# Both attentions of a gated two-block network with single-precision operands in place of fp16 hi/lo pairs

## The edit

The copies that made hi halves of z, keys, values and probabilities for the attentions now write single precision, the subtractions on VectorE that made the lo halves are gone, and each `mm3` of the two attentions becomes one product of single-precision operands. The z that the routers and the dense experts read is still split (`zT_hi`, `zT_lo`). The bias of the first scores becomes one single-precision product in place of two fp16 ones.

```diff
 # ScalarE
-            def probs0_hi(b):
+            def probs0(b):
                 act.wait_ge(s("pT0_ps"), b + 1)
-                a.copy(pTh[:, b, 0:P], bank[2 + b][:, P:2 * P]).then_inc(s("pT0_hi"), 1)
+                a.copy(pT[:, b, 0:P], bank[2 + b][:, P:2 * P]).then_inc(s("pT0"), 1)
...
-            zT_hi(0, 0)
+            zT_full(0, 0)
...
 # TensorE
             def scores0(b):
-                pe.wait_ge(s("zT_lo"), b + 1)
-                pe.wait_ge(s("kq0_lo"), 1)
-                for k in range(K):
-                    mm3(bank[2 + b][:, k * NC:(k + 1) * NC], zTh[:, b, k * P:(k + 1) * P], zTl[:, b, k * P:(k + 1) * P],
-                        kq0h[:, b * NC:(b + 1) * NC], kq0l[:, b * NC:(b + 1) * NC], start=k == 0, stop=False)
-                pe.wait_ge(s("c0_lo"), 1)
-                mm(bank[2 + b][:, 0:P], ones_row[:, :], c0h[0:1, b], start=False, stop=False, skip_group_check=True)
-                mm(bank[2 + b][:, 0:P], ones_row[:, :], c0l[0:1, b], start=False, stop=True, skip_group_check=True).then_inc(s("s0_ps"), 1)
+                pe.wait_ge(s("zT_full"), b + 1)
+                pe.wait_ge(s("kq0_scaled"), 1)
+                for k in range(K):
+                    mm(bank[2 + b][:, k * NC:(k + 1) * NC], zTf[:, b, k * P:(k + 1) * P], kq0g[:, b * NC:(b + 1) * NC],
+                       start=k == 0, stop=False, skip_group_check=True)
+                pe.wait_ge(s("c0"), 1)
+                mm(bank[2 + b][:, 0:P], ones_row32[:, :], c0[0:1, b], start=False, stop=True, skip_group_check=True).then_inc(s("s0_ps"), 1)
...
             def mix0(b):
-                pe.wait_ge(s("pT0_lo"), b + 1)
-                mm3(bank[b][:, :], pTh[:, b, 0:P], pTl[:, b, 0:P], vo0h[:, b], vo0l[:, b]).then_inc(s("o0_ps"), 1)
+                pe.wait_ge(s("pT0"), b + 1)
+                mm(bank[b][:, :], pT[:, b, 0:P], vo0[:, b], start=True, stop=True).then_inc(s("o0_ps"), 1)
...
             def scores1(q):
...
-                    last = mm3(score_bank[q][:, v * 256:(v + 1) * 256], zTh[:, b, k * P:(k + 1) * P], zTl[:, b, k * P:(k + 1) * P], kq1h[:, b], kq1l[:, b])
+                    last = mm(score_bank[q][:, v * 256:(v + 1) * 256], zTf[:, b, k * P:(k + 1) * P], kq1[:, b], start=True, stop=True)
...
             def mix1(q):
...
-                        last = mm3(out1_ps(q)[:, v * D:(v + 1) * D], pTh[:, q % 2, c:c + P], pTl[:, q % 2, c:c + P],
-                                   vo1h[:, b, g, :], vo1l[:, b, g, :], start=g == 0, stop=g == 1)
+                        last = mm(out1_ps(q)[:, v * D:(v + 1) * D], pT[:, q % 2, c:c + P], vo1[:, b, g, :], start=g == 0, stop=g == 1, skip_group_check=True)
...
 # VectorE, gone: kq0 lo, score bias lo, zT_lo of (0, 0), (0, 1), (2, 0), (2, 1), vo0 lo (4 instructions),
 # probs0_lo (2), kq1 lo, vo1 lo, probs1_lo (4), among them:
-            def probs1_lo(q):
-                dve.wait_ge(s("pT1_hi"), q + 1)
-                v.tensor_tensor(pTl[:, q % 2, :], probs_bank[q][:, :], pTh[:, q % 2, :], ALU.subtract).then_inc(s("pT1_lo"), 1)
```

More of the change, by code:

```diff
@@ L89, in gated_blocks_kernel @@
         zTl = sb("zT_lo", [P, B, N], F16)
+        zTf = sb("zT_full", [P, B, N])
         st = sb("stats", [P, T, 6])
@@ L95, in gated_blocks_kernel @@
         mask4g = sb("mask4g", [P, 4])
-        ones_row = sb("ones_row", [1, P], F16)
         ones_row32 = sb("ones_row32", [1, P])
@@ L108, in gated_blocks_kernel @@
         kq0 = sb("kq0", [D, J])
[L109 to L114, removed]
+        kq0g = sb("kq0_scaled", [D, J])
+        c0 = sb("score_bias", [1, B, 4, NC])
+        vo0 = sb("vo0", [P, B, 4, D])
         lay1 = sb("attn1_weights", [P, 4, 512])
@@ L118, in gated_blocks_kernel @@
         vb1 = sb("v_blocks", [P, C1, B, 2, NC])
[L119 to L122, removed]
+        kq1 = sb("kq1", [D, B, H1 * NC])
+        vo1 = sb("vo1", [P, B, 2, D])
         sd = sb("scores_shifted", [P, 2, 512])
         pr = sb("probs", [P, 2, 512])
-        pTh = sb("probsT_hi", [P, 2, 512], F16)
-        pTl = sb("probsT_lo", [P, 2, 512], F16)
+        pT = sb("probsT", [P, 2, 512])
         mx = sb("row_max", [P, 2, 16])
@@ L312, in _ @@
             pool.memset(nhalf[:, :], -0.5).then_inc(s("nhalf"), 1)
-            pool.memset(ones_row[:, :], 1.0)
             pool.memset(ones_row32[:, :], 1.0)
@@ L402, in zT_hi, with zT_full @@
                 a.copy(zTh[:, b, :], bank[b][:, :]).then_inc(s("zT_hi"), 1)
+            def zT_full(i, b):
+                act.wait_ge(s("zT_ps"), i * B + b + 1)
+                a.copy(zTf[:, b, :], bank[b][:, :]).then_inc(s("zT_full"), 1)
             def w0_hi(i):
@@ L430, in _ @@
             act.wait_ge(s("c0_ps"), 1)
-            a.copy(c0h[:, :, :, :], bank[7][0:1, 256:256 + J].rearrange("p (b j) -> p b j", b=B).unsqueeze(2).to_broadcast([1, B, 4, NC])).then_inc(s("c0_hi"), 1)
+            a.copy(c0[:, :, :, :], bank[7][0:1, 256:256 + J].rearrange("p (b j) -> p b j", b=B).unsqueeze(2).to_broadcast([1, B, 4, NC])).then_inc(s("c0"), 1)
             act.wait_ge(s("mask_gated"), 1)
@@ L434, in _ @@
             for k in range(K):
-                last = a.activation(vo0h[:, :, k, :], bank[6][:, 0:B * D].rearrange("p (b d) -> p b d", b=B), ACT.Copy, scale=mask4g[:, k:k + 1])
-            last.then_inc(s("vo0_hi"), 1)
+                last = a.activation(vo0[:, :, k, :], bank[6][:, 0:B * D].rearrange("p (b d) -> p b d", b=B), ACT.Copy, scale=mask4g[:, k:k + 1])
+            last.then_inc(s("vo0"), 1)
             exp0(0)
             w0_hi(1)
-            zT_hi(0, 1)
-            probs0_hi(0)
+            zT_full(0, 1)
+            probs0(0)
             w0_hi(2)
@@ L451, in _ @@
             zT_hi(1, 0)
-            probs0_hi(1)
+            probs0(1)
             act.wait_ge(s("kq1_ps"), 1)
-            a.copy(kq1h[:, :, :].rearrange("p b (h j) -> p h b j", h=H1), bank[5][:, :].rearrange("p (h b j) -> p h b j", h=H1, b=B)).then_inc(s("kq1_hi"), 1)
+            a.copy(kq1[:, :, :].rearrange("p b (h j) -> p h b j", h=H1), bank[5][:, :].rearrange("p (h b j) -> p h b j", h=H1, b=B)).then_inc(s("kq1"), 1)
             w1_hi(1)
@@ L478, in exp1, with probs1 @@
                 a.activation(pr[:, q % 2, :], sd[:, q % 2, :], ACT.Exp, scale=SC1).then_inc(s("exp1"), 1)
-            def probs1_hi(q):
+            def probs1(q):
                 act.wait_ge(s("pT1_ps"), q + 1)
@@ L483, in probs1_hi @@
                     act.wait_ge(s("o1_ps"), q - 1)
-                a.copy(pTh[:, q % 2, :], probs_bank[q][:, :]).then_inc(s("pT1_hi"), 1)
+                a.copy(pT[:, q % 2, :], probs_bank[q][:, :]).then_inc(s("pT1"), 1)
             def z_hi(b):
@@ L492, in _ @@
             act.wait_ge(s("vo1_ps"), 1)
-            a.activation(vo1h[:, :, :, :].rearrange("p b g d -> p (b g d)"), bank[7][:, :], ACT.Copy, scale=tg[:, 1:2]).then_inc(s("vo1_hi"), 1)
+            a.activation(vo1[:, :, :, :].rearrange("p b g d -> p (b g d)"), bank[7][:, :], ACT.Copy, scale=tg[:, 1:2]).then_inc(s("vo1"), 1)
             w1_hi(5)
@@ L506, in _ @@
                 if u == X + 3:
-                    zT_hi(2, 0)
+                    zT_full(2, 0)
                 if u == X + 5:
@@ L510, in _ @@
             w1_hi(10)
-            probs1_hi(0)
+            probs1(0)
             exp1(1)
@@ L514, in _ @@
             w1_hi(12)
-            probs1_hi(1)
-            zT_hi(2, 1)
+            probs1(1)
+            zT_full(2, 1)
             w1_hi(13)
@@ L521, in _ @@
             zT_hi(3, 0)
-            probs1_hi(2)
+            probs1(2)
             z_hi(0)
@@ L562, in _ @@
                 if t == 2:
-                    probs1_hi(3)
+                    probs1(3)
                 if t == 5:
@@ L641, in mix0 @@
             def mix0(b):
-                pe.wait_ge(s("pT0_lo"), b + 1)
-                mm3(bank[b][:, :], pTh[:, b, 0:P], pTl[:, b, 0:P], vo0h[:, b], vo0l[:, b]).then_inc(s("o0_ps"), 1)
+                pe.wait_ge(s("pT0"), b + 1)
+                mm(bank[b][:, :], pT[:, b, 0:P], vo0[:, b], start=True, stop=True).then_inc(s("o0_ps"), 1)
             turn0(0)
             context1(0)
-            pe.wait_ge(s("vo0_lo"), 1)
+            pe.wait_ge(s("vo0"), 1)
             mix0(0)
@@ L671, in logits @@
             def logits(i, b):
-                pe.wait_ge(s("zT_lo"), i * B + b + 1)
+                pe.wait_ge(s("zT_lo"), i // 2 * B + b + 1)
                 pe.wait_ge(s("router"), 1)
@@ L701, in down0 @@
                 if u == 2:
-                    pe.wait_ge(s("vo1_lo"), 1)
+                    pe.wait_ge(s("vo1"), 1)
                 if u == 1:
-                    pe.wait_ge(s("kq1_lo"), 1)
+                    pe.wait_ge(s("kq1"), 1)
                 for k in range(K):
@@ L713, in scores1 @@
                     pe.wait_ge(s("x3"), 2)
-                pe.wait_ge(s("zT_lo"), 2 * B + b + 1)
+                pe.wait_ge(s("zT_full"), B + b + 1)
                 for v in range(2):
                     k = (q % 2) * 2 + v
```

(29 more changed lines are left out.)

## The program it belongs to

```python
x = x + tanh(g_xattn[0]) * L0_xattn(layernorm(x), ctx)   # 1 head, LN on both sides, queries 2x512, 32 keys per batch, width 128
x = x + tanh(g_ffn[0])   * L0_ffn(layernorm(x))          # 8 experts, top 2, all experts computed densely
x = x + tanh(g_xattn[1]) * L1_xattn(layernorm(x), ctx)   # 8 heads of 64, 32 keys
x = x + tanh(g_ffn[1])   * L1_ffn(layernorm(x))          # 8 experts, top 1, MLP 512, tokens sorted by expert
# attention: softmax(q @ k.T * scale) @ v @ Wo + bo
# x: (2, 512, 128) f32, ctx: (2, 32, 96) f32, all weights f32
```

## Baseline

| | before |
|---|---|
| time, median of 3 | 174.56 us |
| the profiled execution's own time | 175.74 us |
| its span | 174.0 us |
| TensorE matmul busy | 128.0 us (74%) |
| VectorE busy | 131.8 us (76%) |
| ScalarE busy | 73.8 us (42%) |
| GpSimd busy | 84.3 us (48%) |
| chain that ended last, by engine | VectorE 42%, TensorE 39%, ScalarE 6%, DMA 4%, issue 4%, GpSimd 3% |

### Profiler output for the unedited kernel

One profiled execution on the slowest core, in us unless ns is written; L12 is line 12 of the kernel. 1 busy time (PEld: TensorE's weight loads), 2 busy tenths in 40 slices (PEclk: granted clock), 3 DMA queues, 4 the chain that ended last, 5 costly groups with the idle time before them and its releaser, 6 DMA issues.

```text
span 174.0 us, 3571 instructions
## 1 busy us (share of the span) xinstructions
PE 128.0 (74%) x1279; PEld 95.0 (55%) x1279; DVE 131.8 (76%) x408; ACT 73.8 (42%) x177; POOL 84.3 (48%) x79
## 2 busy tenths in 40 slices
PE   0397949993698528923391537879999899999991
PEld 0275736371475416712270434657788687878860
DVE  1788985989547997597979789967979966845552
ACT  3038236494276682363123211533454345343421
POOL 4553543658525394458809429930220799900000
PEclk9999999999569985895558555999999999999999
DMA  5999900000000000000000004724445356465301
GB/s 156 344 433 433 390 8 4 0 0 0 4 2 0 0 0 4 0 2 2 0 0 0 4 0 181 301 121 181 187 157 208 147 222 245 181 237 225 148 0 60
DMA packets 4963, 19.94 MB, mean 115 GB/s; under 512 B 554, under 2 KB 1066, under 8 KB 4434
## 3 DMA queue, kind: packets, MB, share of 16 engines
q1 hardware_dynamic: 4946, 19.72, 28.7%
HBM read 7.66 MB, written 0.52 MB: 47 GB/s over the span
## 4 chain that ended last, share of the span: by engine, by line
DVE 42%; PE 39%; ACT 6%; DMA 4%; issue 4%; POOL 3%; DVEq 0%; SPq 0%; POOLq 0%; ACTq 0%
DVE z L915 10%; PE bank L582 5%; PE bank L583 5%; PE bank L584 5%; PE bank L597 3%; DMA tile_weights<-w_split 3%; DVE stats L900 3%; DVE hidden_lo L1055 2%; DVE hidden_lo L1213 2%; DVE w L236 2%; PE bank L798 2%; PE bank L799 2%; PE bank L829 2%; POOL x_res L359 2%; PE bank L842 2%
## 5 line engine op out<-in xcount | busy, mean ns | idle before, releaser
L236 POOL TENSOR_SCALAR w<-slot_row,pos 128x512 f16<-128x512 f16 (+1 forms) x18 | 26.3, 1480 | 9.3 <-DVE pos L1156 9.3
L359 POOL TENSOR_TENSOR x_res<-x_res,expert_out 128x512 f32<-128x512 f32 x16 | 20.9, 1307 | 17.4 <-ACT expert_out L473 13.9
L1213 DVE SCALAR_TENSOR_TENSOR hidden_lo<-bank,hidden_hi 128x512 f16<-128x512 f32 x22 | 15.1, 688 | 11.8 <-ACT hidden_hi L555 11.7
L555 ACT ACTIVATE hidden_hi<-bank 128x512 f16<-128x512 f32 x22 | 13.1, 597 | 22.5 <-PE bank L817 22.5
L337 POOL TENSOR_TENSOR w_split<-w,w_split 128x512 f16<-128x512 f32 x16 | 18.5, 1177 | 7.6 <-ACT w_split L412 7.6
L915 DVE TENSOR_SCALAR z<-x_res,mean_var,rstd 128x128 f32<-128x128 f32 x32 | 20.2, 702 | 1.4 <-POOL rstd L328 1.4
L597 PE MATMUL bank<-early,z 128*128 128x128 f32 x32 | 8.4, 414 | 16.1 <-DVE z L915 16.0
L582 PE MATMUL bank<-sorted_hi,tile_weights 128*128 128x128 f16 x88 | 19.3, 219 | 0.9 <-DVE sorted_lo L1176 0.8
L817 PE MATMUL bank<-tile_is_expert,b_hi_lo 128*128 128x128 f16 x88 | 19.3, 219 | 0.0
L584 PE MATMUL bank<-sorted_hi,tile_weights 128*128 128x128 f16 x88 | 19.3, 219 | 0.0
L583 PE MATMUL bank<-sorted_lo,tile_weights 128*128 128x128 f16 x88 | 19.3, 219 | 0.0
(11 more groups left out here) (188 smaller groups left out, 416.2 us busy)
## 6 DMA issues: line engine op xcount, KB each, us to landing
tile_weights<-w_split SPq DMA_DIRECT2D x22, 512.0 KB, 3.0
w<-in_w_dram SPq DMA_DIRECT2D x2, 2048.0 KB, 15.7
w<-in_w_dram SPq DMA_DIRECT2D x1, 1024.0 KB, 7.4
attn_weights<-in_attn_dram SPq DMA_DIRECT2D x1, 1024.0 KB, 9.3
x_res<-in_x_dram SPq DMA_DIRECT2D x2, 256.0 KB, 3.7
early<-in_early_dram SPq DMA_DIRECT2D x1, 384.0 KB, 4.4
out_dram<-x_res SPq DMA_DIRECT2D x1, 256.0 KB, 2.0
out_dram<-x_res SPq DMA_DIRECT2D x2, 128.0 KB, 1.7
```

What stands on the lines that cost most here:

```text
L236: return eng.tensor_scalar(G[:, t, a:b], iotas[:, a:b], pos[:, t:t + 1], None, ALU.is_equal)
L359: pool.tensor_tensor(half(x, b), half(x, b), yg[:, u % 3, :].rearrange("p (k d) -> p k d", k=K), ALU.add).then_inc(s("x2"), 1)
L1213: v.scalar_tensor_tensor(hl[:, t % 2, :], h1_bank[t % 2][:, :], 0.0, hh[:, t % 2, :], ALU.max, ALU.subtract).then_inc(s("h1_lo"), 1)
```

## Measured

The kernel now needs 2.0% more time.

| | before | after |
|---|---|---|
| time, median (4 runs each) | 174.38 us | 177.64 us |
| lowest and highest | 173.3 to 175.0 | 176.96 to 178.78 |
| the profiled execution's own time | 175.74 us | 178.78 us |
| its span | 174.0 us | 177.0 us |

The kernel became slower: the ratio is 1.020, with a 95% interval of 1.012 to 1.028. The forecast was 176.1 us, so the direction and the range held, and the loss was twice what the sum gave.

A forecast was written before the change was run, and what follows sets the result against it. VectorE was put at 42% of the chain that ended last, TensorE at 39%, with work moving to TensorE. Terms 2.5 + 0.3 - 0.7 - 0.5 = +1.6 us gave 176.1 us, range 173.4 to 178.3.

The forecast's parts named there:

- the sum: Whole kernel: 2.5 + 0.3 - 0.7 - 0.5 = +1.6 us, giving 176.1 us.
- this path and its order: First attention: slower scores delay VectorE's read, then transposes, context products, mix, second scores and normalization; dense experts 2.5 us late.
- the first read: First attention: VectorE's read of the first scores, at 13.99 us before, comes some 1.3 us later.
- the four products: First attention's scores: four single-precision products of 32 columns take about 1.7 us, and the bias 0.4 us.
- the start of the experts: Dense experts, behind the first attention: they begin some 2.5 us late.
- the slip at the second read: First attention: VectorE's read of the second scores, at 22.01 us before, slips by 2 to 2.4 us.
- the mix's four passes: First attention's mix: four passes for three, 512 columns about 1.7 us against three times 0.43; batch 1's mix adds 0.4 us.
- the gain from VectorE: Experts' stage: about 0.7 us back for key, value and z subtractions; second attention: 0.5 us back for one subtraction.
- 0.2 us net in the second attention: Second attention: slower mixes and scores cost 0.3 us near 88 us; the subtraction at 99.95 us leaving gives 0.5 us.
- The rival way: Expert loop, paced by VectorE, absorbs the late start; removed subtractions count in full, about 172.5 us; faster by over 0.5%: 0.2.

## Review

### Why the prediction was right in direction and half in size

**The main cause.** The first attention's scores, in single precision, are short products: four of 32 columns and a bias for each batch. From their start to VectorE's read it was 0.86 us before, and 2.68 us after (13.14 to 15.82 us); batch 1 pays about the same again. With these scores alone put back to fp16 halves, and all else left in single precision, the experts' first product came at 30.10 us, against 30.17 us before the change and 32.53 us after it: the whole delay of 2.36 us went. The ratio fell from 1.020 to 1.0013 (0.9963 to 1.0064), and by the medians of all executions (174.26 to 178.24 us with the scores put back) to 1.007. What the chains leave for the rest of the change is the second mix's fourth pass (0.43 us) and the second attention (0.20 us), so that about 2.4 of the 3.05 us at the last addition, an estimate, are the scores.

**Why they are dear.** Each single-precision score product is two records, and each of the two loads 128 stationary columns in about 0.22 us: eight loads took 1.78 us of the 1.92 us of the scores. With 64 columns streamed in place of 32 the loads took the same 1.78 us. The fp16 records of the same size started every 0.03 us. In the bias the loads are 0.50 of 0.79 us, so they are not all of its price. The Trainium skill, "TensorE: Matmul & The Clock Gate", section "Weight-path perf modes — Fast Weight Load (FWL) and DoubleRow", says that the fast load of a 128-column operand is on only for types other than FP32; the trace agrees, with 0.22 against 0.03 us per record.

**Why it could not hide.** TensorE works through one list. Behind the first scores stand a transpose, the turn, context products, the first mix, more context products and the second scores, so VectorE's first read slipped by 1.83 us, TensorE began the second scores 2.25 us late (20.79 to 23.04 us; 0.54 us of it is the first mix, 1.82 in place of 1.28 us), the second scores added theirs, and VectorE's second read slipped by 3.65 us. That read stands ahead of the normalization for the experts. The normalization began only 2.96 us late (23.23 to 26.19 us), since before the change it had waited 0.60 us for GpSimd, and it ran in 1.11 in place of 2.07 us. Before, GpSimd was at work beside it from 23.55 us, and after, only from 27.20 us; that this is why it was quicker was not tried. The experts' first product was then 2.36 us late. The prediction had this path and its order right. It estimated the first read at 1.3 us late (measured 1.83) and the second at 2 to 2.4 us (3.65): the four products took 1.85 in place of 1.7 us, and the bias 0.74 us in the chain in place of 0.4 us. The bias could have been sized from the kernel before, where a single-precision product of the same shape, one row of ones against 128 columns, has a row of the same 0.79 us as the bias:

```profile
12.41 0.79 PE L618 MATMUL bank<-early,ones_row 1*128 1x128 f32 x2
```

That the start of the experts came out near the forecast (2.36 us late, and 2.88 us behind the second mix, against 2.5) is in part luck: the slip at the second read was mis-sized by over 1.2 us, and the wait and the normalization behind it, which the forecast did not count, gave 1.3 us back.

**The wide products.** The estimate that the mix's four passes of 512 columns take 1.7 us, against 1.28 us for three, held: 1.71 us in the chain for the second mix, 1.81 us for the first. The Trainium skill, "FP8 and Floating Point Precision", section "TensorE Precision Notes", gives true FP32 four passes; the trace agrees, 1.71 us being four times the 0.43 us of one fp16 pass. With the first mix alone put back the ratio was 1.011 (1.0068 to 1.0152). What the two parts give back need not add up: with the scores quick, the addition behind the first mix stood at 19.94 us, where it was before the change (19.90 us), so the first mix's extra pass is hidden there; and the intervals are wide.

**The step that failed: the gain from VectorE.** The sum took back 0.7 us in the experts' stage, for subtractions that are gone there, and 0.2 us net in the second attention (0.3 us lost, 0.5 us won). The experts' stage gave nothing: 2.36 us late at its first product, 2.88 us behind the second mix with its extra pass, 2.84 us late coming out. VectorE lost work there and waited instead. The groups of the loop's own subtraction (busy, mean ns | idle before, releaser), before:

```profile
L1055 DVE SCALAR_TENSOR_TENSOR hidden_lo<-bank,hidden_hi 128x512 f16<-128x512 f32 x16 | 10.9, 686 | 8.0 <-ACT hidden_hi L464 8.0
```

and after:

```profile
L1033 DVE SCALAR_TENSOR_TENSOR hidden_lo<-bank,hidden_hi 128x512 f16<-128x512 f32 x16 | 10.9, 686 | 11.6 <-ACT hidden_hi L461 11.5
```

The idle time ahead of it grew from 8.0 to 11.6 us. How long the loop takes, from the addition behind the second mix to the statistics at its end, also goes with TensorE's level: over the kernels traced it was 41.7 to 42.2 us where twelve of its passes of 512 columns ran at the lower level, and 40.8 to 41.1 us where nine or six did. The two compared here are alike in this, with twelve each (42.17 us before, 42.13 us after). Two more kernels had twelve: 41.72 us without the subtractions (the first mix alone put back) and 41.69 us with them (the second attention alone put back). No gain shows there either, though with a scatter of 0.5 us a small one could hide.

In the second attention the kernel lost 0.42 us where the addition had stood behind a subtraction on VectorE and now waits for the mix (2.84 to 3.26 us late), and won 0.22 us where a subtraction of 0.70 us left the chain and a mix of 2.08 us (with its load) took the place of one of 1.46 us. With the whole first attention put back, this half of the change came to a ratio of 1.0007 (0.9959 to 1.0054): too wide to tell 0.2 us. But the same two stretches took 22.64 us together in both traces with fp16 halves and 22.83 to 22.84 us in all five with single precision, so 0.20 us of loss stands against the 0.2 us of gain in the forecast. In sum, 2.88 in place of 2.5 us, nothing in place of -0.7, and +0.42 and -0.22 in place of +0.3 and -0.5 make the 3.05 us of the traces in place of 1.6.

**The rival way.** The forecast's other side had the experts' loop absorb the late start. It did not: the changed kernel leaves the loop as late as it enters it (2.84 and 2.88 us).

### What to carry to other kernels

Count a single-precision product by its loads as well as by its columns: where few columns stream past a 128-column operand, the loads are the price, and three fp16 products can be many times cheaper than one of single precision. Where the columns are many the two come closer, four passes against three at 512 columns here, and the only stretch that gained (0.23 us) is one where a subtraction of 0.70 us on the critical chain went. Look for what stands behind the product in TensorE's list. Work taken off an engine pays only where that engine is the last to arrive; read it from who waits in the stretch, not from the engine's share of the chain over the whole program.

### What the runs showed of the hardware

TensorE ran the first 31 us or more at its lower level in every kernel traced: a pass of 512 columns took 0.43 us, which is 1.2 GHz, while the granted clock of these stretches stands as 1.00. Later passes took 0.22 us, the 2.4 GHz level. The rise came without an idle gap just before it, and at another point of the list in each execution: during the third pass of the second up product in the kernel before (the pass that starts at 33.40 us), at the end of the same pass in the changed one (it starts at 36.19 us), behind it with the whole first attention put back, and already during the second mix with the scores put back, whose 1.14 us in place of 1.71 us shows it in the chain:

```profile
31.40 1.14 PE bank L644 x2
...
36.91 0.61 DVE x_res L977
```

This execution reached the addition 0.7 us earlier than the kernel before, though its second mix has a pass more. What decides the time of the rise was not tried. It moves single executions by half a microsecond or more, so a difference of that size between two times says little by itself.

The price of a single-precision record goes with the level: in the changed kernel's chain a mix of the second attention, eight records that each load 128 columns and stream 128, took 1.72 us at 90.47 us (0.22 us each) and 0.89 us at 123.35 us (0.11 us each).
